# A graph attention layer: where the first compares run, and the order of the first loads

**Profiler page.** How to read it: one execution, slowest core, us unless ns; L and a number is a source line. 1 busy time by engine, 2 the same in 40 slices (tenths; PEclk the granted TensorE clock), 3 DMA queues, 4 the chain that set the end, 5 groups by cost and what they waited for, 6 DMA issues and landing times.

```text
span 1130.5 us, 16702 instructions
## 1 busy us (share of the span) xinstructions
PE 1030.0 (91%) x4912; PEld 525.6 (46%) x5003; DVE 856.8 (76%) x1922; ACT 858.3 (76%) x1610; POOL 236.7 (21%) x265
## 2 busy tenths in 40 slices
PE   1933969999999999999999999999999999999991
PEld 1733834444444444444444444445454444444541
DVE  3999889866586858586867676777868686868576
ACT  2942968767878787878787878787878878787873
POOL 0177004222121211212121212030302121210000
PEclk9975989999999999999999999999999999999996
DMA  7950009999799998979696969798999999999011
GB/s 162 219 89 1 1 14 203 219 206 179 123 163 164 156 179 137 197 118 216 103 217 102 216 105 212 121 197 137 181 150 168 150 167 151 166 154 163 1 38 40
DMA packets 157403, 160.58 MB, mean 142 GB/s; under 512 B 5170, under 2 KB 153264, under 8 KB 157360
## 3 DMA queue, kind: packets, MB, share of 16 engines
q0 software_dynamic: 135168, 134.23, 72.8%
q1 hardware_dynamic: 22192, 25.82, 8.9%
HBM read 285.86 MB, written 8.39 MB: 260 GB/s over the span
## 4 chain that ended last, share of the span: by engine, by line
PE 83%; DVE 10%; ACT 2%; issue 2%; SPq 1%; DMA 1%; DVEq 0%; ACTq 0%
PE acc L533 75%; PE hp L557 5%; PE acc L503 2%; DVE junk_v L691 2%; DVE c L644 2%; DVE gbuf L838 2%; DMA xz<-in_x 1%; ACT gbuf L342 1%; DVE gbuf L831 1%; DVE st L639 1%; ACT junk_a L349 1%; DVE mT L724 1%; SPq L256 0%; SPq L253 0%; DVE xz L685 0%
## 5 line engine op out<-in xcount | busy, mean ns | idle before, releaser
L533 PE MATMUL acc<-ms,gbuf 128*128 128x512 bf16 x4005 | 885.9, 380 | 11.4 <-ACT ms L397 4.6
L397 ACT ACTIVATE ms<-mT,s 128x512 bf16<-128x512 bf16 x1024 | 639.3, 708 | 110.0 <-PE acc L533 94.3
L533 PEld LDWEIGHTS acc<-ms,gbuf 128*128 128x128 f16 x4096 | 400.6, 98 | 487.2 <-issue 5.3
L303 POOL DMA_DIRECT2D xz<-in_adj x128 | 86.0, 678 | 514.6 <-DVE mT L724 443.2
L724 DVE STREAM_TRANSPOSE mT<-raw 128x2048 uint32<-128x2048 uint32 x64 | 146.4, 2303 | 55.8 <-ACT ms L397 52.2
L303 POOL DMA_DIRECT2D raw<-in_adj x128 | 108.1, 853 | 261.7 <-DVE mT L724 219.8
L724 DVE STREAM_TRANSPOSE mT<-xz 128x2048 uint32<-128x2048 uint32 x64 | 147.9, 2311 | 13.0 <-ACT ms L397 6.3
L503 PE MATMUL acc<-wg,gbuf 128*128 128x256 f32 x256 | 68.9, 417 | 36.0 <-ACT gbuf L355 17.8
L410 ACT ACTIVATE xz<-xz 128x256 f32<-128x256 f32 x64 | 24.5, 408 | 74.1 <-DVE xz L880 72.3
L719 DVE TENSOR_SCALAR xz<-xz 128x8192 bf16<-128x8192 bf16 x32 | 72.8, 2275 | 0.0
L503 PEld LDWEIGHTS acc<-wg,gbuf 128*128 128x128 f32 x256 | 50.1, 206 | 47.4 <-ACT gbuf L355 23.0
(11 more groups left out here) (131 smaller groups left out, 624.4 us busy)
## 6 DMA issues: line engine op xcount, KB each, us to landing
raw<-in_adj POOLq DMA_DIRECT2D x128, 512.0 KB, 11.1
xz<-in_adj POOLq DMA_DIRECT2D x128, 512.0 KB, 8.9
xz<-in_x SPq DMA_DIRECT2D x32, 256.0 KB, 11.9
xz<-in_x SPq DMA_DIRECT2D x16, 512.0 KB, 8.4
out_rows<-xz SPq DMA_DIRECT2D x16, 512.0 KB, 9.4
wa<-in_L_gnn_W_att SPq DMA_DIRECT2D x1, 128.0 KB
gbuf<-in_L_gnn_a_att SPq DMA_DIRECT2D x1, 128.0 KB
wg<-in_L_gnn_W_gcn SPq DMA_DIRECT2D x1, 127.5 KB
```

Of the source, the lines that this page charges most:

```text
L303: pool.dma_start(dst, adj_v[ib, a, :, :, q * QN:(q + 1) * QN]).then_inc(adj_loaded[q], 16)
L397: act.activation(ms[:, (u % 2) * UT + j, :], src, ACT.Copy, scale=beta[:, u * UT + j:u * UT + j + 1]).then_inc(scaled, 1)
L533: i = pe.matmul(acc[b][h][:, :], g[:, t, part, h * P:(h + 1) * P], ms[:, t % SLOTS, :], start=(t == 0 and part == 0), stop=(t == TILES - 1 ...
```

**Old kernel.**

| what | value |
|---|---|
| median of 3 runs | 1129.65 us (1129.61 to 1131.49) |
| profiled execution, its own time | not listed apart from the three runs |
| profiled execution, span | 1130.5 us |
| TensorE matmul (PE) busy | 1030.0 us, 91% |
| vector engine (DVE) busy | 856.8 us, 76% |
| scalar engine (ACT) busy | 858.3 us, 76% |
| GpSimd (POOL) busy | 236.7 us, 21% |
| share of PE in the chain that ended last | 83% |
| mean granted TensorE clock | 0.969 |

**Computes.**

```python
h = relu(layernorm(x))                        # x: 8192 x 256 f32
logx = logmap0(h)
Wx = logx[:, 1:] @ W_gcn                      # 255 x 255
h_in = logmap0(proj(expmap0(concat(0, Wx))))
h = h_in @ W_att                              # 256 x 256
e = h @ a_att[:256] + (h @ a_att[256:]).T
att = softmax(where(adj > 0, e, -9e15), axis=1)   # adj: 8192 x 8192 int32
h_prime = att @ h
emb = proj(elu(h_prime))
out = x + expmap0(sigmoid(logmap0(emb)))
```

**Patch.** The two compares on GpSimd leave; the vector engine makes them where it turns the first block's quarters 0 and 1, as for the other quarters. GpSimd's queue no longer waits for half of x before it loads those two quarters. The weights move from SyncE's queue to the scalar engine's, in another order, and x follows chunk after chunk on SyncE's queue with nothing between. (The last hunk lies in a branch that these inputs do not take.)

```diff
@@ block.sync
-            load_x(0)
-
-            sp.wait_ge(consts_set, 4)
-            sp.dma_start(wg[1:P, 0, 0:D - 1], w_gcn[0:P - 1, :]).then_inc(weights_loaded, 16)
-            sp.dma_start(wg[:, 1, 0:D - 1], w_gcn[P - 1:D - 1, :]).then_inc(weights_loaded, 16)
-            sp.dma_start(wa[:, 0, 0:D], w_att[1:P + 1, :]).then_inc(weights_loaded, 16)
-            sp.dma_start(wa[0:P - 1, 1, 0:D], w_att[P + 1:D, :]).then_inc(weights_loaded, 16)
-            sp.dma_start(a2b[:, :], a_att[D:2 * D, :].rearrange("d o -> o d").to_broadcast([P, D])).then_inc(weights_loaded, 16)
-            for c in range(1, CHUNKS):
+            for c in range(CHUNKS):
                 load_x(c)
@@ block.gpsimd
-            pool.wait_ge(x_loaded[CHUNKS // 2], 16 * QUAD)
             for q in range(NRAW):
                 load_adj(0, q)
-            for q in range(NRAW):
-
-                pool.wait_ge(adj_loaded[q], 16 * QUAD)
-                pool.tensor_scalar(raw[q], raw[q], 0.0, None, ALU.is_gt).then_inc(is_set, 1)
@@ block.scalar
+            act.dma_start(a2b[:, :], a_att[D:2 * D, :].rearrange("d o -> o d").to_broadcast([P, D])).then_inc(weights_loaded, 16)
+            act.wait_ge(consts_set, 4)
+            act.dma_start(wa[:, 0, 0:D], w_att[1:P + 1, :]).then_inc(weights_loaded, 16)
+            act.dma_start(wa[0:P - 1, 1, 0:D], w_att[P + 1:D, :]).then_inc(weights_loaded, 16)
+            act.dma_start(wg[1:P, 0, 0:D - 1], w_gcn[0:P - 1, :]).then_inc(weights_loaded, 16)
+            act.dma_start(wg[:, 1, 0:D - 1], w_gcn[P - 1:D - 1, :]).then_inc(weights_loaded, 16)
             deviation(0)
@@ block.vector, turn_unit
                 if u % 2 == 0:
-                    if not (isinstance(ib, int) and ib == 0 and q < NRAW):
-                        dve.wait_ge(adj_loaded[q], (ib + 1) * (16 * QUAD))
-                        dve.tensor_scalar(raw[q], raw[q], 0.0, None, ALU.is_gt).then_inc(is_set, 1)
+                    dve.wait_ge(adj_loaded[q], (ib + 1) * (16 * QUAD))
+                    dve.tensor_scalar(raw[q], raw[q], 0.0, None, ALU.is_gt).then_inc(is_set, 1)
                     dve.wait_ge(is_set, ib * QTR + (q + 1))
@@ block.vector, other branch
-                dve.wait_ge(is_set, NRAW)
+                for q in range(NRAW):
+                    dve.wait_ge(adj_loaded[q], 16 * QUAD)
```

**Predicted.** The vector engine's stops were taken to bound the first 145 us, TensorE the rest; 1129.65 - 37.7 (stops) - 2.0 (matmuls) + 4.6 (compares) - 3 (start) = 1091.5 us, between 1083 and 1102.

**Outcome.** Slower: a run takes 1.4% more time than it did.

| | before | after |
|---|---|---|
| median | 1130.15 us (1129.61 to 1131.49, 4 runs) | 1145.96 us (1145.0 to 1147.92, 4 runs) |
| ratio of after to before | | 1.0135, 95% interval 1.012 to 1.0151 |
| profiled execution: its time, its span | not listed, 1130.5 us | 1145.0 us, 1143.2 us |
| node stage in steady step (rows made for pair 1) from | 30.97 us | 79.66 us |
| last product's squares done (clamp of n2) | 145.98 us | 158.14 us |

The kernel became slower, by 15.8 us of the medians. The two profiled spans differ by 12.7 us (of the kernel after, the fastest of the four executions was profiled), and three stretches add up to that: the node stage begins 48.7 us later; from that beginning to the clamp it takes 78.5 us instead of 115.0, so 36.5 less; and the rest is 0.5 us longer.

What follows compares the result with a forecast made beforehand.

Steps and rivals of the forecast that it cites:

- the start of the sum: Kernel start: chunk 1 of x, no longer queued behind the weights, and the weights arrive near 20 us, gaining 3 us.
- slowest start: Kernel start, slower case: x falls behind all 25.3 us of adjacency transfers.
- The vector engine's stops: First 145 us: GpSimd's compares hold the vector engine 19.30 and 19.00 us; removing them gives 37.7 us.
- the first compare: Among the node chunks: one compare returns on the vector engine at 2.284 us, counted in full.
- The matmuls after the pause: After the stops: eight matmuls took 3.78 us, later 1.74; without the pause 2.0 us goes too.
- The second compare: In the splitting of the rows: one compare returns on the vector engine at 2.284 us, counted in full.
- The strongest way to a slower time: x behind 25.3 us of adjacency, vector engine's compares stretched to 20.885 us: about 1152 us; slower had chance 0.02.

**Why the prediction was wrong: right about the compares, wrong about the weights.**

**The main cause.** The change made the kernel 15.8 us slower because two weight loads of 127 rows, put on the scalar engine's queue beside a full x queue and a full adjacency queue, landed at 71 us instead of about 22 us, and the node stage (the first 146 us before, in which the nodes are normalised and multiplied chunk by chunk) could not get under way without them. With these two loads cut into 112 and 15 rows, and nothing else different from the changed kernel, the time fell from 1145.96 to 1091.86 us; cut into 113 and 14 rows it was 1141.34 us. The reading is that such a load goes through one transfer engine, where each row takes turns with one packet of each other queue: from 60 to 70 us, when little else was left to move, the trace shows 49, 49 and 49 packets of the three queues in 7.0% of the 16 engines' time, which is about one engine. The Trainium skill states the rule on the page "DMA: Bandwidth & Descriptors", section "Why a DMA increments its semaphore by 16 and not by 1": the number of engines is the largest up to 16 that divides the row count, and 127 rows get one. The runs agree: two loads of 127 or of 113 rows delay the kernel (1145.96 and 1141.34 us), two of 112 rows do not (1091.86 us). The same section names an exception for some copies issued from GpSimd, which spread all the same; with the uncut loads on that queue the kernel took 1090.27 us, which fits.

**The step that failed** is the start of the sum. It took equal shares between the queues, put chunk 1 of x and the weights "near 20 us" and booked a gain of 3 us; the last weights landed at 71.0 us and the node stage began 48.7 us later instead. The shares were indeed equal, but packet by packet on one engine, and the 254 rows of two of the weight loads all stood there. The prediction's slowest start, all 25.3 us of adjacency ahead of x, also assumed transfers that spread over all engines, and so was too small.

Once the rows are spread the step holds in kind. With the two loads cut into 112 and 15 rows the work on the weights begins at 16.6 us, chunk 1 of x is in by 20.9 us, and the node stage is in steady step from 25.24 us instead of 30.97: 5.7 us earlier, where 3 had been booked. It ends at 103.89 us instead of 145.98, 42.1 us earlier, where 40.4 had been booked up to there.

That this kernel took 1091.86 us, where the sum had given 1091.5, is partly luck: its profiled span is 41.8 us shorter than that of the kernel before, the sum had taken off 38.1, and the medians, 1130.76 against 1091.86 us on the same chip, differ by 38.9.

**It could be read from the profile of the kernel before.** Its chain has these pieces at the start, among ordinary issues of 0.3 to 0.4 us:

```profile
2.73 0.33 SPq L252
3.11 3.77 SPq L253
6.92 0.42 SPq L254
7.39 0.31 SPq L255
7.74 5.16 SPq L256
```

L252 and L255 issue the 127-row loads, and the issues right behind them take ten times the usual or more. During the second of them, from 10 to 13 us, the 16 transfer engines are at 0.07 of their time, about one engine's worth; from 15 to 20 us they are at 0.99. An issue that blocks while the engines are nearly idle points to a load that sits on few of them. There the vector engine waited 9.8 us for the weights, in a queue that they shared with x alone; the change put the same loads next to 8.4 MB of x and 4.2 MB of adjacency.

**The vector engine's stops: right.** The prediction laid two pieces of 19.30 and 19.00 us on GpSimd's compares and booked 37.7 us for them, 2.0 us for matmuls slowed after the pause, and 2.3 us back for the first compare: 37.4 us off the node stage. It became 36.5 us shorter. With the compares moved and all loads as before, the kernel took 1098.43 us, 32.3 less than before, and the node stage 78.5 us, as in the changed kernel; so the shortening is not owed to data that were already there. With the compares put back beside the changed loads, a two-input operation of the vector engine took 18.80 us during a compare, and the same operation behind it 0.42 us. The Trainium skill's page "SBUF — State Buffer", section "Who interferes with whom", says that a vector instruction with two inputs in that memory contends with a GpSimd instruction that reads it. The trace agrees: the four operations that were stretched most (19.30 us, a square of xz by itself; 19.00 us, an add of two statistics; 5.60 us, a bias; 18.80 us, a product of two weights) have two such inputs, and a reciprocal with one input took 0.20 us in the middle of a compare. But one-input operations were stretched too, to 1.42 and 1.02 us, at the very end of the two compares of that run; why is open.

**The matmuls after the pause: right in kind.** In stretches of 10 us the granted clock was 0.50 to 0.61 of full speed between 70 and 110 us of the kernel before, where TensorE ran no matmul from 70 to 80 and from 90 to 100 us, and 1.00 from 120 us. So it was at or near the lower of its two levels (1.2 and 2.4 GHz) and then at the higher. In the kernel after it is 1.00 from 80 to 140 us, and eight matmuls take 1.99 us where they had taken 3.78.

**The second compare: about as booked, as far as the runs show.** It was booked in full, 2.3 us in the splitting of the rows. From the end of the node stage to the end of the span the changed kernel takes only 0.5 us longer than the kernel before. But in the two pairs of runs that differ in the compares alone this stretch is 2.2 us longer with the loads as before (986.7 against 984.5 us) and 2.3 us longer with the changed loads (985.1 against 982.8 us). What gave the changed kernel some 1.7 us back there stays open.

**The strongest way to a slower time named the wrong thing.** It had x behind the adjacency and compares stretched on the vector engine; the compares take the same 2284 ns there, and the weights came last, not x. Slower by over 0.2% got a chance of 0.02 and is what happened.

**Why the two parts don't add.** Compares alone: 32.3 us gained. Loads alone: 29.2 us lost (1159.61 against 1130.41). Added up, that would be a gain of 3.1 us; together they lost 15.8. While the vector engine waited for the weights, GpSimd's first compare cost nothing, so moving the compares was worth only 13.7 us (1159.61 to 1145.96) once the loads had been changed.

**What to carry to other kernels.**

Before a small load is put beside big ones, look at its row count: on the queues of SyncE and the scalar engine 127 and 113 rows did not spread here, 112 and 15 did; so cut 127 rows into 112 and 15. An issue instruction many times longer than its neighbours, while the transfer engines are nearly idle, was the sign of such a load in the kernel before. And price a change of several parts by the wait that each part would leave behind: a stop hidden under a new wait is worth nothing.

**What was not expected of the hardware.**

- One row more in each of two loads cost 49.5 us: they were cut at 113 rows instead of 112, 1141.34 against 1091.86 us.
- Each row left on one engine beside two full queues delays the kernel by about 0.21 us, while such a packet itself takes about a third of that (from 25 to 50 us q10's 97 packets took 1.8% of 16 engines: 0.018 x 16 x 25 us / 97 = 74 ns). The rest fits the turns of the two other queues.
- Issuing is not free for the engine that issues: the scalar engine stood for 18.03 and 32.40 us in two weight issues, and its first square root came 40.3 us late. The Trainium skill's page "DMA: Bandwidth & Descriptors", section "Issuing engines are not separate DMA queues", calls the time to start a transfer usually small beside the transfer; for the loads behind these rows the trace shows otherwise: the two issues made up 50.4 of the 71.0 us until the last weights had landed.
